# Graph attention on one core: one gather per node tile from a joint table of x, q and edge offsets, stores in groups of 14 tiles

### What does this kernel compute?

```python
q = (h @ Wq.T + bq).reshape(N, HEAD_DIM, HEADS) * scaling
k = (h @ Wk.T + bk).reshape(N, HEAD_DIM, HEADS)
v = (h @ Wv.T + bv).reshape(N, HEAD_DIM, HEADS)
s = jnp.einsum('edh,edh->eh', q[row], k[col])
m = jax.ops.segment_max(s, row, num_segments=N)
e = jnp.exp(s - m[row]);  z = jax.ops.segment_sum(e, row, num_segments=N)
out = jax.ops.segment_sum((e / z[row])[:, None, :] * v[col], row, num_segments=N)
x = layernorm(x + out.reshape(N, -1) @ Wo.T + bo)
```

### What does the change do?

The table's rows grow to 513 numbers: q, the edge offset, and x. A DRAM-to-DRAM copy, issued behind the first four loads of x, fills in x. One gather per tile brings all of it into `qx`, 4 slots of 14 tiles. For each group of 14 tiles two stores write q and x side by side into `qx_perm`, rows of 512 numbers. The gathers wait for the stores of q of all tiles, the copy and the edge offsets. The later stages load q and x from halves of these rows.

```diff
-QW = D + 1
+QW = 2 * D + 1
+QXS = 520
+QG = 14
+QSLOTS = 4
-        x_all = hots[:, 0:2 * TILES * D].bitcast(F32).rearrange("p (t d) -> p t d", d=D)
+        qx = hots[:, 0:2 * QSLOTS * QG * QXS].bitcast(F32).rearrange("p (s g w) -> p s g w", s=QSLOTS, w=QXS)
...
+                sp.dma_start(node_rows[:, D + 1:QW], x_rows).then_inc(x_copied, 16)
...
-                sp.wait_ge(x_got, 16 * TILES)
-                sp.dma_start(x_perm.rearrange("(t p) d -> p t d", p=P), x_all).then_inc(x_out, 16)
-                    sp.wait_ge(qg_in[j], 16 * turn + 16)
-                    sp.dma_start(q_perm[bass.ds(t * P, P), :], qg[:, j, 0:D]).then_inc(qg_out[j], 16)
+                for g in range(TILES // QG):
+                    sp.wait_ge(qx_in[g], 16 * QG)
+                    sp.dma_start(qx_perm[g * QG * P:(g + 1) * QG * P, 0:D].rearrange("(t p) d -> p t d", p=P),
+                                 qx[:, g % QSLOTS, :, 0:D]).then_inc(qx_out[g % QSLOTS], 16)
+                    sp.dma_start(qx_perm[g * QG * P:(g + 1) * QG * P, D:2 * D].rearrange("(t p) d -> p t d", p=P),
+                                 qx[:, g % QSLOTS, :, D + 1:QW]).then_inc(qx_out[g % QSLOTS], 16)
...
-                for t in range(TILES):
-                    pool.indirect_dma_start(out=x_all[:, t, :], out_offset=None, in_=x_rows,
-                                            in_offset=bass.IndirectOffsetOnAxis(ap=node_id[:, t:t + 1], axis=0),
-                                            bounds_check=NP - 1, oob_is_err=False).then_inc(x_got, 16)
                 for j in range(R):
                     pool.wait_ge(q_out[j], 16 * len(range(j, TILES, R)))
-                    pool.wait_ge(kv_out[j], 16 * len(range(j, TILES, R)))
+                pool.wait_ge(x_copied, 16)
                 pool.wait_ge(starts_out, 16)
...
+                def take_starts(g):
+                    pool.wait_ge(qx_in[g], 16 * QG)
+                    pool.tensor_copy(start_f[:, g * QG:(g + 1) * QG].unsqueeze(2),
+                                     qx[:, g % QSLOTS, :, D:D + 1].bitcast(I32)).then_inc(start_taken, 1)
                 for t in range(TILES):
+                    g, i = t // QG, t % QG
+                    if i == 0 and g:
+                        take_starts(g - 1)
+                    if i == 0 and g >= QSLOTS:
+                        pool.wait_ge(qx_out[g % QSLOTS], 32 * (g // QSLOTS))
+                        pool.wait_ge(start_taken, g)
+                    pool.indirect_dma_start(out=qx[:, g % QSLOTS, i, 0:QW], out_offset=None, in_=node_rows,
+                                            in_offset=bass.IndirectOffsetOnAxis(ap=node_id[:, t:t + 1], axis=0),
+                                            bounds_check=NP - 1, oob_is_err=False).then_inc(qx_in[g], 16)
+                take_starts(TILES // QG - 1)
...
-                    sp.dma_start(q[:, j, :], q_perm[bass.ds(tile * P, P), :]).then_inc(q_in[j], 16)
+                    sp.dma_start(q[:, j, :], qx_perm[bass.ds(tile * P, P), 0:D]).then_inc(q_in[j], 16)
...
-                    sp.dma_start(x[:, j, :], x_perm[bass.ds(t * P, P), :]).then_inc(x_in[j], 16)
+                    sp.dma_start(x[:, j, :], qx_perm[bass.ds(t * P, P), D:2 * D]).then_inc(x_in[j], 16)
```

More of the change, by code:

```diff
@@ L39 @@
 G = 2
-QR = 2 * R
 BP = 65
@@ L63, with prepare @@
 AX = mybir.AxisListType
-def prepare(nc, sem, x_rows, xT, src, dst, wT, bias, woT, kv_rows, node_rows, edge_keys, q_perm, x_perm,
+def prepare(nc, sem, x_rows, xT, src, dst, wT, bias, woT, kv_rows, node_rows, edge_keys, qx_perm,
             ident, ones, upper, bias_parts, ones_b, wo_sb, node_id, start_f, tile_deg, gmax_i):
@@ L90, in prepare @@
         kv_st, q_st = sb("kv_st", [P, R, KVW]), sb("q_st", [P, R, D])
-        qg = kv_st[:, :, :].rearrange("p r w -> p (r w)").rearrange("p (r w) -> p r w", r=QR)
         pid, gray, sgn_i = sb("pid", [P, 1], I32), sb("gray", [P, 1], I32), sb("sgn_i", [P, 9], I32)
@@ L113, in prepare @@
         turned, unturned = sem("turned"), sem("unturned")
-        qg_in, qg_out = ([sem(f"{x}{j}") for j in range(QR)] for x in ("qg_in", "qg_out"))
-        start_taken = sem("start_taken")
+        qx_in, qx_out = [sem(f"qx_in{g}") for g in range(TILES // QG)], [sem(f"qx_out{j}") for j in range(QSLOTS)]
+        start_taken, x_copied = sem("start_taken"), sem("x_copied")
         keys_out, idle_out = sem("keys_out"), sem("idle_out")
-        x_got, x_out = sem("x_got"), sem("x_out")
         SPAN = range(FBITS + 1, FBITS + PBITS + 1)
@@ L407, in _ @@
                 sp.dma_start(wo_sb[:, :, :], woT).then_inc(wo_in, 16)
-                sp.dma_start(q_perm[NP:NP + P, :], x_rows[0:P, :]).then_inc(idle_out, 16)
+                sp.dma_start(qx_perm[NP:NP + P, 0:D], x_rows[0:P, :]).then_inc(idle_out, 16)
                 def load_x(t, j):
@@ L430, in _ @@
                     store_rows(t, t % R)
-                sp.wait_ge(x_got, 16 * TILES)
-                sp.dma_start(x_perm.rearrange("(t p) d -> p t d", p=P), x_all).then_inc(x_out, 16)
-                def store_q(t, j, turn):
-                    sp.wait_ge(qg_in[j], 16 * turn + 16)
-                    sp.dma_start(q_perm[bass.ds(t * P, P), :], qg[:, j, 0:D]).then_inc(qg_out[j], 16)
[L439 to L444, removed]
+                for g in range(TILES // QG):
[4 more added lines that the diff above has]
+                                 qx[:, g % QSLOTS, :, D + 1:QW]).then_inc(qx_out[g % QSLOTS], 16)
+                for j in range(QSLOTS):
+                    sp.wait_ge(qx_out[j], 32 * len(range(j, TILES // QG, QSLOTS)))
                 sp.wait_ge(wo_in, 16)
@@ L450, in _ @@
                     sp.wait_ge(q_out[j], 16 * len(range(j, TILES, R)))
-                for j in range(QR):
-                    sp.wait_ge(qg_out[j], 16 * len(range(j, TILES, QR)))
             @block.gpsimd
@@ L485, in _ @@
                 pool.wait_ge(starts_out, 16)
[L487 to L492, removed]
-                for t in range(TILES):
[L495 to L498, removed]
-                                            in_offset=bass.IndirectOffsetOnAxis(ap=node_id[:, t:t + 1], axis=0),
-                                            bounds_check=NP - 1, oob_is_err=False).then_inc(qg_in[t % QR], 16)
-                    if t >= QR - 1 and t % R == R - 1:
-                        take_starts(t - QR + 1)
@@ L503, in _ @@
-                for u in range(TILES // R * R - R, TILES, R):
-                    take_starts(u)
+                def take_starts(g):
+                    pool.wait_ge(qx_in[g], 16 * QG)
+                    pool.tensor_copy(start_f[:, g * QG:(g + 1) * QG].unsqueeze(2),
+                                     qx[:, g % QSLOTS, :, D:D + 1].bitcast(I32)).then_inc(start_taken, 1)
+                for t in range(TILES):
+                    g, i = t // QG, t % QG
[5 more added lines that the diff above has]
+                    pool.indirect_dma_start(out=qx[:, g % QSLOTS, i, 0:QW], out_offset=None, in_=node_rows,
+                                            in_offset=bass.IndirectOffsetOnAxis(ap=node_id[:, t:t + 1], axis=0),
+                                            bounds_check=NP - 1, oob_is_err=False).then_inc(qx_in[g], 16)
@@ L633, in gnn_kernel @@
         edge_keys = nc.dram_tensor("edge_keys", (SLOTS, 1), I32).ap()
-        q_perm = nc.dram_tensor("q_perm", (TAB * P, D), F32).ap()
-        x_perm = nc.dram_tensor("x_perm", (NP, D), F32).ap()
+        qx_perm = nc.dram_tensor("qx_perm", (TAB * P, 2 * D), F32).ap()
         ident, ones, upper = sb("ident", [P, P]), sb("ones", [P, P]), sb("upper", [P, P])
@@ L644, in gnn_kernel @@
         gmax_i = sb("gmax_i", [1, 1], I32)
-        prepare(nc, sem, x_rows, xT, src, dst, wT, bias, woT, kv_rows, node_rows, edge_keys, q_perm, x_perm,
+        prepare(nc, sem, x_rows, xT, src, dst, wT, bias, woT, kv_rows, node_rows, edge_keys, qx_perm,
                 ident, ones, upper, bias_parts, ones_b, wo_sb, node_id, start_f, tile_deg, gmax_i)
@@ L678, in gnn_kernel, with one_round @@
         with nc.Fori(0, (gmax + (C - 1)) // C):
-            one_round(nc, sem, kv_rows, edge_keys, q_perm, ident, ones, upper, node_id, start_f, tile_deg,
+            one_round(nc, sem, kv_rows, edge_keys, qx_perm, ident, ones, upper, node_id, start_f, tile_deg,
                       acc, runmax, cols, mask, step_tab, round_base)
-        finish(nc, sem, out, x_perm, ident, bias_parts, ones_b, wo_sb, node_id, acc)
-def one_round(nc, new_sem, kv_rows, edge_keys, q_perm, ident, ones, upper, node_id, start_f, tile_deg,
+        finish(nc, sem, out, qx_perm, ident, bias_parts, ones_b, wo_sb, node_id, acc)
+def one_round(nc, new_sem, kv_rows, edge_keys, qx_perm, ident, ones, upper, node_id, start_f, tile_deg,
               acc, runmax, cols, mask, step_tab, round_base):
@@ L1074, in _, with finish @@
                 pool.sem_clear(numbers)
-def finish(nc, sem, out, x_perm, ident, bias_parts, ones_b, wo_sb, node_id, acc):
```

(1 more changed line is left out.)

### What did one profiled run look like?

The page is one execution under the profiler, slowest core; times in us unless marked ns, Lnnn a source line. Parts: engine busy times, 40 slices in busy tenths (PEclk is TensorE's granted clock), DMA queues, the critical chain, the costliest instruction groups (busy, mean ns, idle before and its releaser), DMA issues. The chain is left out here.

```text
span 3834.8 us, 81094 instructions
## 1 busy us (share of the span) xinstructions
PE 2593.5 (68%) x8615; PEld 1471.8 (38%) x8615; DVE 2998.0 (78%) x9476; ACT 2290.4 (60%) x9987; POOL 2362.6 (62%) x2269
## 2 busy tenths in 40 slices
PE   2999779655000277777777777777777777777787
PEld 2788667433000133333333333333333333333354
DVE  8554675789602499999989999899889999988688
ACT  0100001222000388888888898898888888888676
POOL 3320230037467777777777777777777777777545
PEclk9965667867555699999999999999999999999799
DMA  1210112526851488888888888888888888888944
GB/s 35 67 39 28 45 45 77 101 88 183 258 158 25 116 247 243 243 243 244 244 238 243 247 251 242 237 252 244 239 240 246 243 247 241 244 237 221 178 134 138
DMA packets 384358, 699.01 MB, mean 182 GB/s; under 512 B 67526, under 2 KB 253030, under 8 KB 384152
## 3 DMA queue, kind: packets, MB, share of 16 engines
q0 software_dynamic: 153088, 492.76, 46.5%
q1 hardware_dynamic: 218506, 204.47, 16.9%
q10 hardware_dynamic: 12702, 1.10, 0.7%
HBM read 619.59 MB, written 78.70 MB: 182 GB/s over the span
## 5 line engine op out<-in xcount | busy, mean ns | idle before, releaser
L940 POOL DMA_INDIRECT kv<-kv_rows,idx x1698 | 1797.0, 1058 | 550.5 <-issue 378.4
L992 ACT ACTIVATE pv<-kv,s 128x33 f32<-128x33 f32 x6792 | 1621.8, 310 | 56.5 <-ACT s L986 35.6
L1054 PE MATMUL sum_ps<-pv,ident 128*128 128x264 f32 x1698 | 619.5, 447 | 661.4 <-DVE pv L842 660.6
L802 DVE TENSOR_TENSOR prod<-kv,q 128x512 f32<-128x512 f32 x849 | 587.1, 692 | 174.4 <-DMA kv<-kv_rows,idx 163.1
L1054 PEld LDWEIGHTS sum_ps<-pv,ident 128*128 128x128 f32 x1698 | 258.7, 192 | 1020.8 <-DVE pv L842 1020.5
L1058 PE MATMUL sum_ps<-pv,ident 128*128 128x264 f32 x1698 | 593.5, 432 | 74.9 <-DVE pv L850 65.4
L1056 PE MATMUL sum_ps<-pv,ident 128*128 128x264 f32 x1698 | 608.1, 441 | 37.9 <-ACT pv L992 21.2
L809 DVE TENSOR_REDUCE s<-prod 128x16 f32<-128x512 f32 x849 | 576.1, 679 | 8.3 <-issue 0.3
L513 PE MATMUL hist_ps<-hots 125*98 125x128 bf16 x1600 | 372.0, 408 | 123.5 <-DVE hots L179 123.5
L513 PEld LDWEIGHTS hist_ps<-hots 125*98 125x98 bf16 x1600 | 370.2, 258 | 125.0 <-issue 68.9
L1056 PEld LDWEIGHTS sum_ps<-pv,ident 128*128 128x128 f32 x1698 | 266.0, 192 | 344.0 <-ACT pv L992 335.8
(11 more groups left out here) (167 smaller groups left out, 2772.4 us busy)
## 6 DMA issues: line engine op xcount, KB each, us to landing
q<-q_perm SPq DMA_DIRECT2D x849, 128.0 KB
kv<-kv_rows,idx POOLq DMA_INDIRECT x1698
kv_rows<-kv_st SPq DMA_DIRECT2D x98, 260.0 KB, 3.4
xt_sb<-in_xT SPq DMA_DIRECT2D x98, 128.0 KB, 3.3
node_rows<-q_st SPq DMA_DIRECT2D x98, 128.0 KB, 3.6
x_perm<-hots SPq DMA_DIRECT2D x1, 12544.0 KB, 40.1
q_perm<-kv_st SPq DMA_DIRECT2D x98, 128.0 KB, 1.9
x<-x_perm SPq DMA_DIRECT2D x98, 128.0 KB, 2.0
```

The source lines that it names most:

```text
L802: dve.tensor_tensor(prod[:, :, :], kv[:, j, :, 0:D], q[:, j, :].unsqueeze(1).to_broadcast([P, G, D]), ALU.mult).then_inc(prod_made, 1)
L940: pool.indirect_dma_start(out=kv[:, j, g, :], out_offset=None, in_=kv_rows, in_offset=bass.IndirectOffsetOnAxis(ap=idx[:, j, g:g + 1], axi ...
L992: last = act.activation(pv[:, b, V * VW + at_h:V * VW + at_h + HD + 1], kv[:, j, V, D + at_h:D + at_h + HD + 1], ACT.Copy, scale=s[:, b, V ...
L1054: pe.matmul(sum_ps[b][:, 0:VW], ident[:, :], pv[:, b, g * VW:(g + 1) * VW], start=g == 0, stop=False)
```

### How long did it take before?

| what | us |
| --- | --- |
| median of 3 runs (range) | 3833.63 (3820.27 to 3846.54) |
| the profiled execution: its own time beside its span | 3834.8 (both are this span) |
| node ids ready (end of the idle time ahead of the x gathers) | 824.7 |
| DVE, last sort operation, idle for 121.0 us behind it | about 1029 |
| first instruction of the stage behind `prepare` | 1148.4 |
| first k/v gather of `one_round` | 1295.8 |
| DVE, ACT, POOL busy | 2998.0, 2290.4, 2362.6 |

### What did the forecast say?

GpSimd's gather chain ending the preparation was the bound: from 933 us, 132 of issues, 27 of waits and 16 of landing and store gave 1108, put at 1116 against 1142: 26 us gained, 3808 us, range 3785 to 3830.

### What happened to the run time?

Change in run time: +2.6%.

The kernel became slower: 3931.31 us median against 3826.95 us before, ratio 1.026 (95% interval 1.023 to 1.029). The forecast had been 3808 us, in a range of 3785 to 3830.

The account below looks back on a forecast made before the run.

Parts of the forecast that it names:

- nothing ahead of the gathers would move: Preparation before the gathers: node ids still at 825 us, last q rows landed by about 933.
- the landing of the last q rows: End of preparation: store issued at 928.8 us, landed by about 933; the remaining gathers can't begin before it.
- the copy of x would cost nothing: Early preparation: the copy runs while queues are nearly idle, and nothing needs it before 933 us.
- one gather in place of two with grouped stores: End of preparation: 98 x gathers and a 31.2 us hole removed; end at 1116 instead of about 1142, gain 26 us.
- gathers and stores getting in each other's way: End of preparation: the two overlap imperfectly, so the end was put at 1116 us, not 1108.
- issue pace and six waits: GpSimd's gather chain: 98 issues at 1.35 us take 132 us; six waits at group ends add some 27.
- The end before: End of preparation in the original kernel, taken as about 1142 us.
- The main loop: Later stage, paced by its own gathers, q loads keeping 1 KB rows: it and the finish should not move.
- the strongest way to the slower side: Gathers and group stores slow each other; main loop's 849 tile loads stretch 0.07 us each: about 3885 us; over 1% slower: 0.05.

### Why was the prediction wrong?

**The main cause of the slowdown is the distance between rows of the table.** The diff widened a row from 257 to 513 numbers, so that rows lie 2,052 bytes apart. ScalarE's store of the edge offsets, which the diff doesn't touch, writes 4 bytes into each of 12,544 rows; beside row stores and x loads it kept the DMA engines full for about 150 us in place of 20, and the node ids came 305.9 us behind the degree counts in place of 201.8. The original kernel with nothing but that distance changed (and the rows filled up with zeros by one more store a tile) lost 84 us there and took 3939.0 us against 3863.91; with 2,180 bytes it took 3869.73, and with 2,080 bytes 3840.15 against 3843.21. The changed kernel at 2,180 bytes took 0.986 of the original's time (0.983 to 0.990).

**The step that failed is that nothing ahead of the gathers would move.** The prediction took the time at which the node ids are ready (825 us) and the landing of the last q rows (933 us) as fixed, and counted only gathers and stores behind them. They came at 952 and about 1060. It has no term for the offset store, as the diff has no line of it; but every access to `node_rows` changed its stride. The chain of the damage is plain in the waits: x tiles came late (45.6 us to landing in place of 3.0), TensorE stood in its projection for up to 61.8 us, the sort's transposes stood behind that, and DVE waited 82.7 us for one. The offsets are issued from ScalarE and the x tiles from SyncE, and still the one slowed the other. The Trainium skill ("DMA: Bandwidth & Descriptors", section "Issuing engines are not separate DMA queues") says that transfers of all issuers run on the same 16 engines and interleave; the trace agrees: SyncE's x loads slowed while ScalarE's store ran, and all queues together moved 1 to 20 GB/s from 702 to 770 us.

**That the copy of x would cost nothing was wrong as well.** It was said to run early, while the queues are nearly idle, and to be needed by nobody before 933 us; no duration was given for it. Nobody waits for the copy itself. But it outlasted the idle stretch, and an x tile issued behind it on the same queue at 147.5 us did not come until 186, TensorE waited 30.0 us, and the degree counts ended 23.6 us later. With the copy alone left out (and a second store of q in its place) they ended at 622.1, and the later loss shrank from 104 us to 78. The copy takes 169.1 us at 2,052 bytes and 67.8 at 2,180, where it delays nothing: this loss, too, is gone with the other distance.

**The gathers and stores themselves were foreseen, and undersized.** The prediction gave 26 us for one gather in place of two with grouped stores; the stretch from node ids to the next stage shrank by 46.7, and by as much (47.4) in the changed kernel with rows 2,180 bytes apart, where gathers began at 933.2 us just as foreseen. About 8 of the missing 20 us had been set aside for gathers and stores getting in each other's way, which didn't show: 98 gathers took 152.5 us from first to last issue in that run, where issue pace and six waits had given 159. The end before was taken as 1142 us, where the next stage began at 1148.4. The three make up the 20.

**The main loop stayed as forecast.** Most of the strongest way to the slower side had been put there, in q loads from rows 2 KB apart (59 of the some 77 us that lead to its 3885; the other 18 were given no sum); the main loop and the finish together took 2686.5 us against 2686.4. So close an agreement is chance, as the same part took 2685 to 2731 us over all profiled runs, but nothing like 59 us was lost.

What stays open is why 2,052 is bad and 2,080 is not. The Trainium skill (same page, section "Latency and other measured facts") reports copies whose rate falls at row pitches of large powers of two and comes back with 4 KiB of padding though not with 192 bytes, and marks aliasing of memory channels as an inference. Those pitches are 512 KiB and more, no run here has them; here 28 bytes of padding were enough.

The 4-byte stores need nothing beside them to be slow. When the changed kernel stored the offsets a second time, into another table with the same distance between rows, ScalarE stood for 109.6 us in the issue of the second store, and for part of that time these stores were all that the engines worked on: 3,961 in 40 us, where the kernel before had made 8,982 in 20. The node ids then came 325.9 us behind the degree counts, 20 more than with one store; as ScalarE's stand delayed the sort too, this doesn't tell whether the price of such stores adds up. How much the row stores lengthen the 150 us, and why the later loss is 104 us with the copy of x and about 80 without it, wasn't separated.

### What carries over to other kernels?

A wider table row changes every access to the table, those that the diff doesn't show too: list them all, the strided 4-byte ones first. When a table's row width changes, time one padded width beside it; here 28 bytes of padding decided about 83 us. A bulk transfer put into an idle stretch delays what is issued behind it when it outlasts the stretch (169.1 us here; at 67.8 it did no harm), and an engine that stands waiting, as TensorE did for its x tile, passes that on to work queued behind that has nothing to do with it.

### What did the runs show of the hardware?

- 12,544 stores of 4 bytes kept the engines full for about 20 us at 1,028, 2,080 or 2,180 bytes between rows, and for about 150 us at 2,052, beside stores into the same table.
- A DRAM-to-DRAM copy of 12,544 KB into 1 KB pieces took 169.1 us at 2,052 bytes between pieces and 67.8 at 2,180; the store of as much from SBUF into contiguous rows had taken 40.1 us.
- With no other transfers under way, 3,961 stores of 4 bytes at 2,052 bytes between rows took 40 us; at 1,028 bytes, 8,982 took 20 us beside row stores.
- A second store of 12,544 times 4 bytes, issued right behind the first, held ScalarE for 109.6 us in its issue; the first had taken 1.5.
